# Indirect DMAs of GpSimd with at most two outstanding in a two-layer mixture-of-experts kernel

**Profile.** How to read it: one execution, slowest core, us unless ns; L and a number is a source line. 1 busy time by engine, 2 the same in 40 slices (tenths; PEclk the granted TensorE clock), 3 DMA queues, 4 the chain that set the end, 5 groups by cost and what they waited for, 6 DMA issues and landing times.

```text
span 877.9 us, 12085 instructions
## 1 busy us (share of the span) xinstructions
PE 763.4 (87%) x3192; PEld 544.6 (62%) x3193; DVE 316.8 (36%) x861; ACT 190.8 (22%) x416; POOL 192.2 (22%) x247
## 2 busy tenths in 40 slices
PE   7798736899999999199998998939999999999368
PEld 5677625667677674067667875526766767775246
DVE  5689402222222222032337767202333333330043
ACT  1432102233333321011222643010111111112010
POOL 0656670040000007600000332740000000005700
PEclk9899986999999999689999989979999999999779
DMA  9997140332112116950002034221212211212311
GB/s 320 414 326 277 67 142 30 135 135 66 60 66 66 60 49 197 332 237 0 0 0 96 1 137 175 100 81 30 66 60 66 66 60 66 66 47 85 108 60 48
DMA packets 58460, 96.47 MB, mean 110 GB/s; under 512 B 6720, under 2 KB 49344, under 8 KB 54976
## 3 DMA queue, kind: packets, MB, share of 16 engines
q1 hardware_dynamic: 52288, 79.34, 25.7%
q0 software_dynamic: 6144, 16.79, 6.0%
HBM read 61.50 MB, written 34.60 MB: 109 GB/s over the span
## 4 chain that ended last, share of the span: by engine, by line
PE 75%; issue 9%; another core or an unknown queue 8%; DVE 5%; DMA 1%; ACT 1%; POOL 0%; SPq 0%; DVEq 0%; ACTq 0%
PE ps L1392 17%; PE ps L1369 16%; PE ps L1431 12%; PE ps L1419 9%; PE ps L1199 9%; PE ps L1292 4%; PE ps L1255 3%; DVE units L1025 2%; PE ps L1269 2%; PE ps L1234 1%; PE ps L1205 1%; DMA z_all<-queue 1%; PE ps L1348 1%; PE ps L1216 0%
## 5 line engine op out<-in xcount | busy, mean ns | idle before, releaser
L1431 PE MATMUL ps<-units,ring 128*128 128x256 f32 x512 | 123.0, 402 | 54.5 <-issue 19.1
L1369 PE MATMUL ps<-units,ring 128*128 x336 | 158.4, 594 | 1.3 <-issue 0.4
L1392 PE MATMUL ps<-units,ring 128*128 x672 | 158.8, 380 | 0.4 <-issue 0.4
L1431 PEld LDWEIGHTS ps<-units,ring 128*128 128x128 f32 x512 | 102.9, 203 | 76.9 <-issue 24.8
L1392 PEld LDWEIGHTS ps<-units,ring 128*128 128x128 f32 x672 | 121.3, 190 | 13.8 <-issue 0.7
L1419 PE MATMUL ps<-znt,units 128*128 (+1 forms) x256 | 114.4, 603 | 5.8 <-issue 4.1
L642 POOL DMA_INDIRECT z_all<-answer,pos_i x32 | 30.5, 952 | 358.6 <-DMA answer<-ring 349.5
L1369 PEld LDWEIGHTS ps<-units,ring 128*128 128x128 f32 x336 | 63.4, 190 | 46.6 <-issue 42.6
L1419 PEld LDWEIGHTS ps<-znt,units 128*128 128x128 f32 x256 | 48.9, 193 | 66.8 <-issue 65.1
L617 POOL DMA_INDIRECT queue<-z_all,pos_i x64 | 63.0, 985 | 44.5 <-DVE table L988 25.6
L1292 PE MATMUL ps<-units 128*128 128x256 f32 x248 | 59.4, 397 | 11.1 <-ACT units L743 6.6
(11 more groups left out here) (149 smaller groups left out, 745.9 us busy)
## 6 DMA issues: line engine op xcount, KB each, us to landing
units<-in_units SPq DMA_DIRECT2D x24, 1024.0 KB, 9.8
z_all<-queue SPq DMA_DIRECT2D x84, 128.0 KB
answer<-ring SPq DMA_DIRECT2D x84, 128.0 KB, 1.7
queue<-ring SPq DMA_DIRECT2D x1, 5888.0 KB, 27.4
queue<-ring SPq DMA_DIRECT2D x1, 4864.0 KB, 34.3
units<-in_x_cols SPq DMA_DIRECT2D x4, 512.0 KB, 8.7
res<-in_x_rows SPq DMA_DIRECT2D x4, 512.0 KB, 9.0
units<-in_w1c SPq DMA_DIRECT2D x4, 512.0 KB, 6.5
```

The source lines that it names most:

```text
L1369: i = mm(ps[2 + s][:, :], q_col[:, s, k, :], flat[:, bass.ds(at + k * HID, HID)], start=(k == 0), stop=(k == KC - 1))
L1392: i = mm(ps[6 + s][:, 0:D], q_hidc[:, s, c, :], flat[:, bass.ds(at + W2_AT + c * D, D)], start=(c == 0), stop=(c == HC - 1))
L1431: m = mm(ps[6 + j % 2][:, 0:D], hid_col[:, c, j * P:(j + 1) * P], units[:, u, at:at + D], start=(c == 0), stop=(c == 2 * HC - 1))
```

**Starting point.**

| what | before |
|---|---|
| time, median of 3 runs (lowest to highest) | 791.27 us (789.89 to 792.49) |
| span of the profiled execution (no other time of it is given) | 877.9 us |
| TensorE busy | 763.4 us, 87% |
| VectorE, ScalarE, GpSimd busy | 316.8, 190.8, 192.2 us |
| mean granted TensorE clock | 0.944 |
| 64 scatters (line 617), mean | 985 ns, first at 93.9, last at 582.9 us |
| 64 gathers (line 642), mean | 952 and 956 ns, first at 328.9, last at 834.3 us |
| VectorE line 1121, waiting for "remote" | 47.0 us in 2 waits |

**Computes.**

```python
def _moe(xn, gate_w, gate_b, ew1, eb1, ew2, eb2):          # layer 0: 6 experts, K = 2
    logits = xn @ gate_w + gate_b
    tw, ti = jax.lax.top_k(logits, K)
    tw = jax.nn.softmax(tw, axis=-1)
    w_full = jnp.sum(tw[..., None] * jax.nn.one_hot(ti, E, dtype=tw.dtype), axis=-2)
    h = jax.nn.gelu(jnp.einsum('bsd,edh->besh', xn, ew1) + eb1[None, :, None, :], approximate=False)
    eo = jnp.einsum('besh,ehd->besd', h, ew2) + eb2[None, :, None, :]
    return jnp.einsum('bse,besd->bsd', w_full, eo)
...
xn = _layernorm(x, ln_g, ln_b)
abel = jax.nn.gelu(xn @ aw1 + ab1, approximate=False) @ aw2 + ab2
nonabel = _rotate(_moe(xn, gate_w, gate_b, ew1, eb1, ew2, eb2), gens)   # four matrix exponentials
...
routed = jax.vmap(lambda rw_, W1_, W2_: _ffn(xf, rw_, W1_, W2_))(rms_w, w1, w2)   # layer 1: 14 experts, TOP_K = 2
routed_out = jnp.einsum('end,ne->nd', routed, masked)
shared = jax.vmap(lambda rw_, W1_, W2_: _ffn(xf, rw_, W1_, W2_))(rms_w_s, w1_s, w2_s).sum(0)
return (routed_out + shared).reshape(B, T, D)
...
x = x + _L0_ffn_ref(_L0_cond_ref(x, cond_8, ...), ...)
x = x + _L1_ffn_ref(_L1_cond_ref(x, cond_8, ...), ...)
return x
```

**Modification.** GpSimd counts the transfers of the first choice of expert on one semaphore and those of the second on another, and before each transfer from the second tile on it waits until the earlier one of the same choice has landed. Those who wait for scattered or gathered rows wait for both counts; `mix` and `final` now wait for their own tile where they waited for its group of four.

```diff
@@ -399,7 +399,7 @@
             y.o = sem(f"answer_product{l}")
             y.oc = sem(f"answer_copied{l}")
             y.ostore = [sem(f"answer_stored{l}_{i}") for i in range(2)]
-            y.gather = [sem(f"answers_gathered{l}_{g}") for g in range(NGROUPS)]
+            y.gather = [sem(f"answers_gathered{l}_{k}") for k in range(TOPK)]
             y.dh = sem(f"dense_hidden_product{l}")
             y.da = sem(f"dense_hidden_activated{l}")
             y.do = sem(f"dense_product{l}")
@@ -434,8 +434,8 @@
         EARLY = EXPERTS[0]
 
         def all_scattered(eng, y):
-            eng.wait_ge(y.scat[0], 16 * TOPK * EARLY)
-            eng.wait_ge(y.scat[1], 16 * TOPK * (NT - EARLY))
+            for k in range(TOPK):
+                eng.wait_ge(y.scat[k], 16 * NT)
 
         block = ctx.enter_context(nc.Block())
 
@@ -480,7 +480,8 @@
             sp.dma_start(eb1_sb, eb1).then_inc(s_eb, 16)
             zero_queue(1)
 
-            sp.wait_ge(L[0].scat[0], 16 * TOPK * EARLY)
+            for k in range(TOPK):
+                sp.wait_ge(L[0].scat[k], 16 * EARLY)
             sp.dma_start(eb2_sb, eb2).then_inc(s_eb, 16)
 
             def load_masked(q):
@@ -614,9 +615,11 @@
                 pool.wait_ge(s_qzero[l], 16)
                 for t in range(NT):
                     for k in range(TOPK):
+                        if t:
+                            pool.wait_ge(y.scat[k], 16 * t)
                         nc.gpsimd.indirect_dma_start(
                             queue[l], bass.IndirectOffsetOnAxis(pos_i[:, k, t:t + 1].bitcast(U32), 0),
-                            z_all[:, t, :], None).then_inc(y.scat[t >= EARLY], 16)
+                            z_all[:, t, :], None).then_inc(y.scat[k], 16)
 
             def mask_weights():
 
@@ -638,10 +641,12 @@
                     all_scattered(pool, y)
                 for t in range(NT):
                     for k in range(TOPK):
+                        if t:
+                            pool.wait_ge(y.gather[k], 16 * t)
                         to = z_all[:, t, :] if k == 0 else second[:, t, :]
                         nc.gpsimd.indirect_dma_start(
                             to, None, answer[l],
-                            bass.IndirectOffsetOnAxis(pos_i[:, k, t:t + 1].bitcast(U32), 0)).then_inc(y.gather[t // GROUP], 16)
+                            bass.IndirectOffsetOnAxis(pos_i[:, k, t:t + 1].bitcast(U32), 0)).then_inc(y.gather[k], 16)
 
             entry(0)
             low_terms()
@@ -1122,7 +1127,8 @@
 
             def mix(t):
 
-                dve.wait_ge(L[0].gather[t // GROUP], 16 * TOPK * GROUP)
+                for k in range(TOPK):
+                    dve.wait_ge(L[0].gather[k], 16 * (t + 1))
                 V.tensor_scalar(z_all[:, t, :], z_all[:, t, :], gate_w8[:, 0, t:t + 1], None, ALU.mult).then_inc(s_mixa, 1)
                 dve.wait_ge(s_mixa, t + 1)
                 V.scalar_tensor_tensor(z_all[:, t, :], second[:, t, :], gate_w8[:, 1, t:t + 1], z_all[:, t, :],
@@ -1162,7 +1168,8 @@
                 fin = Chain(dve, s_fin, FINAL_STEPS)
                 for t in tiles:
                     fin.start(t)
-                    dve.wait_ge(L[1].gather[t // GROUP], 16 * TOPK * GROUP)
+                    for k in range(TOPK):
+                        dve.wait_ge(L[1].gather[k], 16 * (t + 1))
                     dve.wait_ge(L[1].doc, t + 2)
                     fin.then(V.scalar_tensor_tensor(res[:, t, :], z_all[:, t, :], gate_w8[:, 0, t:t + 1],
                                                     res[:, t, :], ALU.mult, ALU.add))
```

**After the run.** Run time went up by 1.5%.

| what | before | after |
|---|---|---|
| time, median (lowest to highest) | 791.88 us (789.89 to 792.57), 4 runs | 802.29 us (801.0 to 808.93), 4 runs |
| ratio, 95% interval | 1 | 1.0153 (1.0111 to 1.0195) |
| span of the profiled execution | 877.9 us | 799.2 us (its own time 801.0 us) |
| TensorE busy; mean granted clock | 763.4 us; 0.944 | 748.2 us; 0.975 |
| GpSimd idle ahead of a scatter or gather, waiting for an earlier one to land | 0 | 80.7 us (28.2 scatters; 30.5 and 22.0 gathers of the first and second choice) |

The kernel is 10.4 us slower, while the profiled span is 78.7 us shorter. The two do not contradict each other: the execution that the first trace caught was longer than any timed one. A second trace of the unedited kernel, taken with the experiments, has a span of 790.4 us at a time of 792.19 us, with TensorE busy for 749.7 us at a mean granted clock of 0.980.

A forecast was written before the change was run, and what follows sets the result against it. The prediction took TensorE, 87% busy, to bound the kernel. About 4 us for layer 0 and 2 us for layer 1, less a little for shrinking gaps, made 5 us: 796 us, between 780 and 814 us.

The forecast's parts named there:

- The end of the layer 0 scatter starts the routed tiles in a timed run: Layer 0: the apparent 29 us to spare is the profile's own, so the scatter's lengthening counts in full, about 4 us.
- Two outstanding pace the scatter at 2.5 us or a little more for each pair: GpSimd scatters: a transfer lands some 2.5 us after issue starts, so two outstanding allow almost the pace of now.
- 3 to 6 us for 32 scatters: GpSimd: total cost of new waits and waking from them over 32 scatters, 3 to 6 us.
- the new waits: GpSimd: waiting and waking add 0.1 to 0.2 us per transfer, estimated from the 0.30 us already spent between two.
- In layer 1 about half of the lengthening counts, 2 us: Layer 1: scatter ends near 585 us, TensorE reaches routed tiles at 603.77 us after some 18 us of gaps; 2 us counts.
- The gathers have slack: Both gathers: their rows are needed tiles later, so they have slack.
- Gaps that close would make it faster, 778 us: Rival: gaps are partly real, come from many transfers under way and close with two at most: 778 us; chance of faster 0.27.

**Why the prediction was right, and which sizes were off.**

The main cause of the measured loss: with at most two indirect DMAs outstanding, GpSimd scatters at the pace of their landing, and both scatters end on TensorE's path, since the routed tiles of a layer start only when all its rows lie in the queue. The kernel went from 791.88 to 802.29 us. Holding the scatters alone cost all of it (801.36 us); letting four be outstanding cost nothing (791.19 us against 790.57 us).

The direction and the mechanism were right. The size was not: the forecast loss was about 5 us, the measured one 10.4 us. That 802.29 us lies within the stated 780 to 814 us says little, since that range reaches from a clear gain to a clear loss.

- **The end of the layer 0 scatter starts the routed tiles in a timed run: right.** The first trace showed 29 us to spare between the scatter's end and the first routed tile, because VectorE had stood for 33.46 us. The prediction took that standing for a property of the traced execution, since the span was 87 us above every time. A second trace of the same kernel, with a span of 790.4 us, has no such standing, and TensorE waits 0.70 us for the queue; in the kernel after it waits 7.17 us. With layer 0's scatter alone held, the kernel took 796.96 us, 4.65 us above ten unedited runs (792.31 us) and 6.4 us above 25 others (790.57 us); the prediction had 4 us.
- **Two outstanding pace the scatter at 2.5 us or a little more for each pair: right.** It was 2.67 us: 2.40 us to land and 0.27 us to the next issue. That is 0.07 us more for each transfer, where 0.1 to 0.2 us had been put down, and makes 15 x 0.14 = 2.1 us for a scatter. The Trainium skill's page "DMA: Bandwidth & Descriptors", section "Anatomy of one DMA — SWDGE (gpsimd) path", gives a DMA from GpSimd a fixed cost of about 2.0 us, most of it the receipt of the last write, plus its bytes over 436 GB/s; for 128 KB that is an estimate of 2.3 us. The trace agrees, with 2.40 us; how the fixed cost divides no run here shows.
- **3 to 6 us for 32 scatters: the sum came out right by luck.** Its one term, the new waits, was put too high, and another was missing. The layer 0 scatter became 5.5 us longer, that of layer 1 6.0 us. Beyond the 2.1 us of pace, 3.4 and 3.9 us come from a few late landings (one trace, read from its rows). While the 768 KB load of the second expert bias ran (issued at 111.54 us), a scatter landed after 4.87 us and held GpSimd for 2.91 us; beside a 1 MB weight load at the start of layer 1's scatter one took 6.35 us. With nothing holding GpSimd back such a landing costs nothing: in the unedited trace the slowest took 4.8 us, and no scatter waited for it. With two outstanding it stops the issue. Two more landings took 3.2 and 3.3 us; while each of them is under way (between 132 and 133 and between 525 and 526 us) the queue that the profile calls "instruction" moves a packet of 0.02 MB. Its only other packet during the two scatters falls beside the landing of 6.35 us (496 to 497 us). That these packets make the landings late was not tested.
- **In layer 1 about half of the lengthening counts, 2 us: wrong, and the main step that made the forecast of 796 us too low.** It was read from a trace with 18 us of gaps in the dense work beside the scatter. In an undisturbed trace the dense work ends at 536.3 us, the queue is first read at 536.94 us, and TensorE waits for it by 2.69 us before the change and 8.87 us after. With layer 1's scatter alone held the kernel took 797.4 us, 7.5 us more (0.60 to 1.25%). Counted in full in both layers, the prediction's own 4 us would have given 8 us.
- **The gathers have slack: right, as far as the times can tell.** With the gathers left as they were and the scatters held, the time was the same as with both held (801.36 and 802.29 us), though the layer 1 gather grew from 39.8 us (733.37 to 773.1 us) to 49.3 us from first to last issue (740.71 to 790.01 us). In the traces the stretch from that gather's first issue to the end of the span is 57.0 us in the unedited kernel and in the four edited ones with free gathers, and 58.5 us with the gathers held; whether these 1.5 us recur no run shows.
- **Gaps that close would make it faster, 778 us: did not happen.** Only the traced span fell, by 78.7 us. A second trace of the unedited kernel has none of these gaps, so the timed runs had nothing of the kind to give back.

**What to carry to other kernels.**

Before limiting outstanding transfers, set the issue pace times the depth against the time to land plus the time until the next issue, and leave a margin for late landings. Here 2 x 1.27 us fell just short of 2.40 + 0.27 us and had no margin for landings of 3.2 to 6.35 us; 4 x 1.27 us was enough. When a trace's span lies far above the timed runs, stage boundaries and slacks read from it are not those of a timed run: ask which waits would vanish, and which one then ends last. A transfer that looks hidden in such a trace may be what starts the next stage, as both scatters were here.

**What the runs showed of the hardware.**

One execution of a kernel can be long in a way its repeats are not. The first trace spans 877.9 us and has VectorE standing for up to 33.46 us and ScalarE for up to 10.5 us, without a wait that the profile can name, while GpSimd issues indirect DMAs; 35 other runs of the same code took 785.97 to 794.86 us. No run here shows what caused it, nor whether fewer outstanding transfers would have prevented it.

A 128 KB scatter lands 2.4 us after its issue starts, as a median, whether two, four or any number may be outstanding. The late ones of the kernel after had other traffic beside them: 4.87 us beside a 768 KB load, 6.35 us beside a 1 MB load. The gathers did change with the depth: their median landing was 3.4 us in the unedited kernel and 2.9 us with two outstanding.
